# One-hots of sixteen steps in two VectorE instructions, from bf16 tensors with two steps interleaved

## What was changed

Both one-hot tensors become `[P, 2, SPAN / 2, P, 2]`: the elements of two neighbouring steps lie side by side, and the iota is stored with each number twice. The two tables of places, f32, are copied to bf16 once ahead of the loop. In a span VectorE then has two instructions over 128x2048 elements, each with two bf16 tensors as inputs, in place of 32 over 128x128 with an f32 scalar per partition. TensorE reads every one-hot with a step of two elements, and waits once for all one-hots of a span, where it waited once for every four steps.

```diff
-        iota = net.sb(sc, "iota_half", [P, P], BF16)
+        iota = net.sb(sc, "iota_half", [P, P, 2], BF16)
...
-        OHS = net.sb(sc, "onehot_src", [P, 2, SPAN, P], BF16)
-        OHD = net.sb(sc, "onehot_dst", [P, 2, SPAN, P], BF16)
+        OHS = net.sb(sc, "onehot_src", [P, 2, SPAN // 2, P, 2], BF16)
+        OHD = net.sb(sc, "onehot_dst", [P, 2, SPAN // 2, P, 2], BF16)
+        places = net.sb(sc, "local_half", [P, 2, bk.S], BF16)
...
-                dve.tensor_copy(iota[:, :], net.iota[:, :]).then_inc(net.dve_done.sem, 1)
+                dve.tensor_copy(iota[:, :, :], wide(net.iota[:, :], 2, 2)).then_inc(net.dve_done.sem, 1)
...
+                dve.wait_ge(net.loaded.sem, net.loaded.after(32))
+                dve.tensor_copy(places[:, :, :], local[:, :, :]).then_inc(net.dve_done.sem, 1)
...
+                def onehot(n, k, to):
+                    of = places[:, k, n * SPAN:(n + 1) * SPAN].rearrange("p (h e) -> p h e", e=2)
+                    return dve.tensor_tensor(to, wide(iota[:, :, :], 1, SPAN // 2), wide(of, 2, P), ALU.is_equal)
+
                 def onehots(i, b, n):
                     dve.wait_ge(counted.sem, counted.after(n + 1))
-                    for e in range(SPAN):
-                        col = slice(n * SPAN + e, n * SPAN + e + 1)
-                        dve.tensor_scalar(OHS[:, b, e, :], iota[:, :], local[:, 1, col], None, ALU.is_equal)
-                        ins = dve.tensor_scalar(OHD[:, b, e, :], iota[:, :], local[:, 0, col], None, ALU.is_equal)
-                        if e % GS == GS - 1:
-                            ins.then_inc(onehot_ready.sem, 1)
+                    onehot(n, 1, OHS[:, b, :, :, :])
+                    onehot(n, 0, OHD[:, b, :, :, :]).then_inc(onehot_ready.sem, 1)
...
+                    pe.wait_ge(onehot_ready.sem, onehot_ready.after(n + 1))
                     for e in range(SPAN):
-                        if e % GS == 0:
-                            pe.wait_ge(onehot_ready.sem, onehot_ready.after(n * (SPAN // GS) + (e // GS + 1)))
-                        pe.matmul(pC[:, b, bass.ds(place[e], 1), :], OHS[:, b, e, :], OHD[:, b, e, :], start=False,
-                                  stop=False, skip_group_check=True)
+                        pe.matmul(pC[:, b, bass.ds(place[e], 1), :], OHS[:, b, e // 2, :, e % 2],
+                                  OHD[:, b, e // 2, :, e % 2], start=False, stop=False, skip_group_check=True)
```

More of the change, by code:

```diff
@@ L887, in _ @@
                 dve.memset(zero[:, :], 0.0).then_inc(net.dve_done.sem, 1)
-                dve.wait_ge(net.dve_done.sem, net.dve_done.after(4))
+                dve.wait_ge(net.loaded.sem, net.loaded.after(32))
+                dve.tensor_copy(places[:, :, :], local[:, :, :]).then_inc(net.dve_done.sem, 1)
+                dve.wait_ge(net.dve_done.sem, net.dve_done.after(5))
         net.loaded.passed(32)
-        net.dve_done.passed(4)
+        net.dve_done.passed(5)
         def spans(body):
```

## The program it belongs to

```python
def _L1_gnn_ref(x, src, dst):            # with self loops
    ...
    xs = x * norm_in[:, None]
    h = jax.ops.segment_sum(xs[s], d, num_segments=N)
    return h * norm_out[:, None]

def _L2_gnn_ref(embeddings, edge_index):
    ...
    norm = deg_inv_sqrt[row] * deg_inv_sqrt[col]
    msgs = embeddings[row] * norm[:, None]
    out = jax.ops.segment_sum(msgs, col, num_segments=num_nodes)
    return out
```

## Where the time went without the edit

| what | value |
|---|---|
| median of 3 runs | 5484.96 us |
| profiled execution, its own time | 5479.65 us |
| its span in the profile | 5477.8 us |
| granted TensorE clock, mean over the span | 0.737 of full speed |
| PE / PEld busy | 3303.4 / 2743.4 us (60% / 50%) |
| DVE / ACT / POOL busy | 4018.3 / 2062.7 / 2480.7 us (73% / 38% / 45%) |
| DMA | 955.06 MB, mean 174 GB/s |
| first and last one-hot at L903 | 2186.7 and 2644.0 us |
| L926: one weight load / one matmul, median | 98 / 228 ns |

### Profiler output for the unedited kernel

One profiled execution on the slowest core, in us unless ns is written; L12 is line 12 of the kernel. 1 busy time (PEld: TensorE's weight loads), 2 busy tenths in 40 slices (PEclk: granted clock), 3 DMA queues, 4 the chain that ended last, 5 costly groups with the idle time before them and its releaser, 6 DMA issues. The chain is left out here.

```text
span 5477.8 us, 81945 instructions
## 1 busy us (share of the span) xinstructions
PE 3303.4 (60%) x19951; PEld 2743.4 (50%) x19952; DVE 4018.3 (73%) x11972; ACT 2062.7 (38%) x5007; POOL 2480.7 (45%) x2471
## 2 busy tenths in 40 slices
PE   0784555555531783666798576666663566666662
PEld 0332545455530562444797466566652456555652
DVE  5774787777656777999435587787877577878886
ACT  0574444444420000333100255555560155555552
POOL 0002777777750000000001777777740777777750
PEclk6886566766655996888898577777776577777776
DMA  4595555555531561444675666666650566666661
GB/s 109 236 377 197 150 149 150 149 150 149 153 109 41 159 186 58 198 202 201 267 279 184 173 198 202 200 199 200 199 156 24 161 196 201 199 199 199 200 175 37
DMA packets 607881, 955.06 MB, mean 174 GB/s; under 512 B 66169, under 2 KB 403497, under 8 KB 589819
## 3 DMA queue, kind: packets, MB, share of 16 engines
q1 hardware_dynamic: 484370, 625.02, 34.2%
q0 software_dynamic: 118064, 322.86, 21.4%
q10 hardware_dynamic: 5048, 2.49, 0.2%
HBM read 576.77 MB, written 373.33 MB: 173 GB/s over the span
## 5 line engine op out<-in xcount | busy, mean ns | idle before, releaser
L1514 POOL DMA_INDIRECT k_rows<-kv_conv,src_i x1616 | 1627.9, 1007 | 2040.3 <-DVEq L2021 1548.6
L1514 POOL DMA_INDIRECT k_rows<-fused_table,pidx_i x808 | 818.0, 1012 | 283.4 <-issue 169.1
L2056 PE MATMUL pQX<-QX,onehotT 128*128 x3232 | 675.8, 373 | 438.3 <-DVE weight_terms L1918 334.3
L2056 PEld LDWEIGHTS pQX<-QX,onehotT 128*128 128x128 f32 x3232 | 586.7, 269 | 500.9 <-issue 500.1
L2071 PE MATMUL pA<-summands,onehot_sum 128*128 128x136 f32 x3040 | 609.6, 360 | 258.3 <-DVE more_sums L1954 231.1
L1686 PE MATMUL pQX<-QX,onehotT 128*128 x1616 | 446.0, 446 | 456.1 <-DVE rule_scores L1651 442.7
L2121 ACT ACTIVATE away<-iota,dloc 128x128 f32<-128x128 f32 x1616 | 516.0, 390 | 537.8 <-PE pA L2071 530.6
L2071 PEld LDWEIGHTS pA<-summands,onehot_sum 128*128 128x128 f32 x3040 | 531.5, 256 | 317.2 <-DVE summands L1962 178.7
L1917 DVE TENSOR_TENSOR products<-k_rows,pQX 128x512 f32<-128x512 f32 x404 | 275.1, 681 | 489.4 <-DMA k_rows<-kv_conv,src_i 487.5
L1686 PEld LDWEIGHTS pQX<-QX,onehotT 128*128 128x128 f32 x1616 | 370.5, 287 | 478.5 <-issue 478.5
L2144 ACT CAST onehotT<-pT 128x512 f32<-128x512 bf16 x404 | 236.7, 586 | 514.1 <-PE pT L2048 507.1
(11 more groups left out here) (502 smaller groups left out, 6300.4 us busy)
## 6 DMA issues: line engine op xcount, KB each, us to landing
second_halves<-k_rows SPq DMA_DIRECT2D x606, 256.0 KB, 2.9
v_rows_back<-second_halves SPq DMA_DIRECT2D x404, 256.0 KB, 4.1
fused_table<-fused_rows SPq DMA_DIRECT2D x200, 512.0 KB, 5.1
pair_matrices<-counts SPq DMA_DIRECT2D x88, 1024.0 KB, 3.9
pair_counts<-pair_matrices SPq DMA_DIRECT2D x50, 1600.0 KB, 6.3
rows<-second_halves SPq DMA_DIRECT2D x202, 256.0 KB, 2.8
k_rows<-kv_conv,src_i POOLq DMA_INDIRECT x1616
k_rows<-fused_table,pidx_i POOLq DMA_INDIRECT x808
```

The lines of the kernel that those rows point to most:

```text
L1514: pool.indirect_dma_start(out=slots[:, g, e, :], out_offset=None, in_=table, in_offset=bass.IndirectOffsetOnAxis(ap=indices[:, k:k + 1], a ...
L2056: ins = pe.matmul(pQX[:, e, 0:D + H], OT[:, (n - 1) % 2, e, :], net.QX[:, bass.ds(t, 1), 0:D + H], start=True, stop=True)
```

## Forecast, written ahead of the run

It took VectorE, at 5.2 us a span, to bound the loop. A span falling to 4.6 us takes off 0.6 x 88, about 53 us; copying the places costs some 3 us. Forecast 5433 us, range 5392 to 5474 us.

## Measured

Run time stayed within half a per cent, down by 0.15%.

The changed kernel took 5471.68 us against 5480.02 us (medians of 20 runs each), a ratio of 0.9985 with a 95% interval of 0.9979 to 0.9992: about 8 us, 0.15%, where 47 to 52 us had been forecast (5433 against 5480 or 5485 us). The profiled execution's span went from 5477.8 to 5469.9 us. The new pace of the loop is read from the stores, whose first and last issue stand in the view of single instructions: (2649.1 - 2195.3) / 87 = 5.22 us a span before, (2639.5 - 2192.9) / 87 = 5.13 us after.

The account below looks back on a forecast made before the run.

Parts of the forecast that it names:

- VectorE bound the loop before: Loop of 88 spans: VectorE busy 457.77 of 464.00 us, 5.2 us a span, claimed to set the pace.
- two instructions over 2048 elements would take 2.27 us each: VectorE's one-hots: at most about 2.27 us each, 4.5 us a span, or near 2.3 us a span at double rate.
- the one copy of the places would cost some 3 us: Ahead of the loop: copying the places once was to add some 3 us to the program.
- TensorE's reads with a step of two elements might cost a weight load more: TensorE's 16 products a span: 98 ns more each, span about 6.0 us, program about 5555 us; strongest way to slower.
- the chained stores would allow 4.2 to 4.4 us a span: Stores chained one behind another: landing 3.9 us after issue, with the issue itself 4.2 to 4.4 us a span.
- a span would fall to 4.6 us: Whole loop: a span falls from 5.2 us to between 4.3 and 5.1 us, likeliest 4.6.
- TensorE's long gaps: TensorE between spans: 40 gaps totalling 107.2 us; if they only filled VectorE's time, a span could take 4.4 us.
- its worst case: TensorE's pace if half the gaps stay long: 5.1 us a span, the upper end of the forecast span.

## Review

### Why the prediction was wrong

**That VectorE bound the loop before: right.** It was busy 457.77 of 464 us there, and taking TensorE's register load out of the old loop left the time at 5479.04 us against 5478.72.

**That two instructions over 2048 elements would take 2.27 us each at one element a cycle, or half of that: right.** With both inputs in bf16 they took 1.22 us each, and 2.29 us with one of them in f32. The Trainium skill, "VectorE: DVE Perf Modes", section "What auto-detection actually checks", has a double rate for a two-source operation when every tensor is 16-bit and its elements lie next to each other; the 1.22 and 2.29 us agree with it.

**That the one copy of the places would cost some 3 us: too high, and small.** It took 1.63 us.

**That TensorE's reads with a step of two elements might cost a weight load more: no.** A product's weight load took 98 ns by the median before and after, its matmul 228 and 230 ns.

**That the chained stores would allow 4.2 to 4.4 us a span: a bound indeed, a little lower at 4.12 us, but not the one that held.** It shows once TensorE's register load is done a single time ahead of the loop instead of in every span.

**That a span would fall to 4.6 us, since part of TensorE's long gaps only filled time that VectorE left: wrong, and this is the step that failed.** The gaps did not shrink: 40 of 2.7 us before, 41 of 2.8 us after. What stands in them is work of TensorE's queue that no busy time counts: the load of 17 words into registers, 2.28 us a span in the mean, 200 us over the 88 spans, run through in turn with 2.86 us of zeroing and products. Together they make 5.13 us, against the 5.22 us of the loop that VectorE had bound. That is the main cause of the outcome: VectorE's limit lay only 0.08 us a span above that of TensorE's queue, 87 x 0.08 or about 7 us in all. What more was taken off VectorE brought nothing: with one f32 input it worked 4.6 us a span in place of 2.4, and the pace was 5.12 us.

The runs show the load as the cause. With it done once ahead of the loop, the changed kernel took 5386.85 us, 85 us less (every span then uses the first one's places, so the counts are wrong); the kernel before gained nothing from the same edit, 5479.04 against 5478.72 us. With a second load in every span the changed kernel took 5560.34 us, 89 us more. With stores of 12 matrices in place of 16 the loads came out 24 us shorter in all, and the loop became 24 us shorter, 5448.65 us.

The profile had misled: its waits gave the long gaps to ScalarE's copies, one of which had often ended shortly before. But the program there asks only for the copy of two spans earlier, for which the product just ahead on the same queue had waited already. That TensorE waited for one-hots only 18 times before the change, 6.3 us in all, was a sign that it had little to gain from them.

The prediction had the pace at which all gaps stay as they are, 5.1 us, as its worst case, and gave it too little weight: with the 5.13 us measured it was the case. Its own numbers make that case 5.15 us ((47.7 + 107.2) / 87 of gaps, 296.31 / 88 of work), which leaves some 5 us to gain, and so a time above 5474 us, where its range ended. That the measured 5471.68 us lies inside the range is luck: the kernel before took 5480.02 us over 20 runs, where the forecast had started from 5484.96.

The Trainium skill, "Runtime: NRT & Kernel Launch", section "The ~15µs preamble/postamble breakdown", gives about 1.3 us for such a load of registers, there from HBM; the shortest of this loop, from SBUF, took 1.36 us, which agrees, and the median one 2.24 us, which is well above.

### What to carry to other kernels

Before an engine's work is cut, count what the next engine's queue does between its busy stretches: register loads, address arithmetic and waits are in its instruction list though not in its busy time, and a gap that a view puts down to another engine should be checked against the wait that the program really has there. In the kernel before, the load took 2.19 us a span in the mean, and the shortest stretch from one load's end to the next load's start was 2.72 us: together 4.91 us, at most 27 us to gain in 88 spans of 5.22 us, where 53 had been counted on. When a change takes a limit away, and the next one lies 2% under it, both have to go: in this loop the faster one-hots alone were worth 8 us, the load done once alone 0, and the two together 92. The 92 are a bound, as the spans need their own places.

### What the runs showed of the hardware

A load of 17 words from SBUF into TensorE's registers took from 1.35 to 3.1 us, is counted as no engine's busy time, and held up the matmuls behind it for its whole length. Loads of fewer words were shorter: elsewhere in the changed kernel, 808 loads of four words on the same queue took 0.33 us by the median.

The load's length went with the store that was under way. The first one of the changed kernel, before any store, took 1.38 us. Of the 86 loads behind the first store, the 42 that started 0.5 to 1.5 us after a store's issue took 2.6 to 3.1 us, and the 28 that started 2.5 to 3.0 us after one took 1.6 to 1.7 us. With two loads a span, the 24 first loads that started over 3 us after a store's issue took 1.35 to 1.38 us; the three that started 1.64 us after one took 2.32 to 2.34 us, whether ScalarE's copies ran beside them for 0.4 or for 1.3 us. With stores of 1 MB the mean load was 2.28 us, with 768 KB 2.00 us. That stores slow the load is read from these numbers; by which path they meet was not tried.
